# First cross attention rebuilt: head pairs in the scores, wide exponentials, probabilities turned in blocks of 103, row sums from a column of ones; FFN weight sums moved into attention 0

### What does this kernel compute?

```python
x = x + _L0_attn_ref(_layernorm(x), ...)
x = x + _L0_xattn_ref(_layernorm(x), ctx_1024, ctx_1024, mask_BxS2_if1, Wq, Wk, Wv, Wo)
x = x + _L0_ffn_ref(_layernorm(x), ...)
...
# _L0_xattn_ref, 16 heads of 32, 77 keys
Q, K, V = proj(query, Wq), proj(key, Wk), proj(value, Wv)
scores = einsum('bhqd,bhkd->bhqk', Q, K) / sqrt(32)
scores = where(mask == 0 or causal, -inf, scores)
attn = softmax(scores, axis=-1)
out = einsum('bhqk,bhkd->bhqd', attn, V)
return out.reshape(B, Nq, 512) @ Wo
...
# in _L0_ffn_ref
def weight_quant(w):
    scale = 1.0 / clip(mean(abs(w)), 1e-5)
    return clip(round(w * scale), -1, 1) / scale
```

### Which lines change?

Keys: a chunk's operand is now 128 x 154, with two blocks of 77 columns in each 64-row half; the scores of eight heads come from four matmuls of 64 rows by 154 columns, two per half, each half into a bank of its own. Except for tile 0, the mask is added from a single row. VectorE takes the maximum over eight heads and subtracts it into `probs`; ScalarE takes one exponential over 616 columns. Probabilities are left undivided. Each group of four heads (308 columns) is turned in three blocks of 103 columns (the last one overlaps) and multiplied with a block matrix of values, 103 x 132, that carries a column of ones per head; the sums come out beside the result, `combine` divides, and the result is transposed by four more transposes (`turn_a`). The block matrix is filled by small transfers in attention 0. The rows of the output projection weight are permuted on the host to match the new order of heads.

The normalisations of the tiles and of the early FFN tiles, the quantising pass and the scaling of the FFN weights go from VectorE to ScalarE; of the weight rounding VectorE keeps one pass and GpSimd one. The eight absolute-value passes over the FFN weights move from the first four iterations of cross attention to the last ones of attention 0. The order of stages is new on all engines, and `AHEAD` is 9 instead of 10.

```diff
...
+            sp.wait_ge(values_zero, 1)
+            sp.wait_ge(v_kept, 1)
+            source = v_ones.rearrange("k (q c r n) d -> k q c r n d", q=2, c=2, r=2)
+            for m, j, k, first, count in SEGMENTS:
+                c, n = divmod(j, 2)
+                for q in range(2):
+                    sp.dma_start(x0.values[first:first + count, 2 * q:2 * q + 2, m, j * (DK + 1):(j + 1) * (DK + 1)],
+                                 source[k:k + count, q, c, :, n]).then_inc(x0.values_in, 16)
+            sp.wait_ge(x0.values_in, 2 * len(SEGMENTS) * 16)
...
-                        nc.scalar.activation(x0.keys[r, :, g * K:(g + 1) * K],
+                        nc.scalar.activation(x0.keys[r, :, g % 2 * K:(g % 2 + 1) * K],
                                              psG[r, 0:DC * K].rearrange("p (j k) -> p j k", j=DC),
                                              ACT.Copy, scale=float(DK) ** -0.5).then_inc(k_kept, 1)
                 if t == CONTEXT_AT + 1:
                     act.wait_ge(v_psum, 1)
-                    nc.scalar.copy(x0.values[:].rearrange("k h n -> k (h n)"), psG[0:K]).then_inc(v_kept, 1)
+                    act.wait_ge(ones_made, 1)
+                    nc.scalar.copy(v_ones[:, :, 0:DK], psG[0:K].rearrange("k (h n) -> k h n", h=H)).then_inc(v_kept, 1)
...
+            def weight_sums(t, p):
+                for u in range(2 * (t - SUMS_AT), 2 * (t - SUMS_AT) + 2) if t >= SUMS_AT else ():
+                    act.wait_ge(ffn_in[u // 4], 64)
+                    if u:
+                        act.wait_ge(x0.summed, u)
+                    nc.scalar.activation(ffn.ternary(1), ffn.raw(u), ACT.Abs,
+                                         accum_out=x0.sums[:, u // 4, u % 4:u % 4 + 1]).then_inc(x0.summed, 1)
+            run_stages(act, [(1, high_x), (0, high_weights), (2, square_sums), (2, context), (2, weight_sums)])
...
+GROUPS = 4
+BLOCKS = 3
+ROWS = 103
+STARTS = (0, ROWS, HC * K - ROWS)
+SEGMENTS = tuple((m, j, k, first, count) for m, j, k, first, count in (
+    (0, 0, 0, 0, K), (0, 1, 0, K, ROWS - K), (1, 1, ROWS - K, 0, 2 * K - ROWS), (1, 2, 0, 2 * K - ROWS, 2 * ROWS - 2 * K),
+    (2, 2, 2 * ROWS - 2 * K, 2 * ROWS - STARTS[2], 3 * K - 2 * ROWS), (2, 3, 0, ROWS - K, K)))
...
-        self.keys = ph.sb("keys", [P, DC, HC * K])
-        self.values = ph.sb("values", [K, H, DK])
+        self.keys = ph.sb("keys", [P, DC, 2 * K])
+        self.values = ph.sb("values", [ROWS, GROUPS, BLOCKS, HC * (DK + 1)])
+        self.values_in = ph.sem("values_in")
+        self.sums = ph.sb("sums", [P, 2, 4])
+        self.summed = ph.sem("summed")
...
+        psS = ps[:, 2:4, 0:HC * K]
+        psP = lambda g: ps[0:ROWS, 4 + g % 2, 0:BLOCKS * P]
+        psO = ps[:, 6:8, 0:2 * HC * (DK + 1)]
+        psO_heads = psO.rearrange("t q (n k) -> t q n k", k=DK + 1)
...
-                nc.gpsimd.tensor_tensor(moved[:, p], q_hat[:, t], gf[:], ALU.mult).then_inc(moved_ready, 1)
+                nc.gpsimd.tensor_tensor(q_hat[:, t], q_hat[:, t], gf[:], ALU.mult).then_inc(moved_ready, 1)
...
+            def integers_of_weights(u):
+                pool.wait_ge(clipped, u + 1)
+                nc.gpsimd.tensor_scalar(ffn.ternary(u), ffn.raw(u), -1.0, 1.0, ALU.max, ALU.mult).then_inc(w_ready, 1)
...
+            run_stages(pool, [(0, move), (0, layernorm_scale), (2, chunk(integers_of_weights)), (AHEAD + 1, early(roots))])
...
-            def normalise(t, p):
-                reached(dve, rstd_ready, t)
-                freed(dve, xnT_psum, t)
-                nc.vector.tensor_scalar(xn[:, p, :], x[:, t], mv[:, p, 0:1], rstd[:, p:p + 1],
-                                        ALU.subtract, ALU.mult).then_inc(xn_ready, 1)
...
-            def tops(chunks):
-                def stage(t, p):
-                    for j in chunks:
...
-                return stage
+            def shift(q, t, p):
+                reached(dve, scores, t, q + 1, 2)
+                eight = slice(8 * q, 8 * q + 8)
+                masked = psS.rearrange("t r (n k) -> t r n k", n=HC)
+                nc.vector.tensor_reduce(top[:, p, eight].rearrange("t (r n) -> t r n", r=2), masked, AX_X,
+                                        ALU.max).then_inc(top_ready, 1)
+                reached(dve, top_ready, t, q + 1, 2)
+                freed(dve, pT_psum, t, GROUPS, GROUPS)
+                nc.vector.tensor_tensor(probs[:, p, 2 * q:2 * q + 2].rearrange("t r (n k) -> t r n k", n=HC), masked,
+                                        top[:, p, eight].rearrange("t (r n) -> t r n", r=2).unsqueeze(3)
+                                        .to_broadcast([P, 2, HC, K]), ALU.subtract).then_inc(shifted, 1)
+            def combine(t, p):
+                reached(dve, mixed, t, GROUPS, GROUPS)
+                nc.vector.reciprocal(inv[:, p].rearrange("t (q n) -> t q n", q=2), psO_heads[:, :, :, DK]).then_inc(inv_ready, 1)
+                reached(dve, inv_ready, t)
+                freed(dve, aT_psum, t, back=1)
+                nc.vector.tensor_tensor(a[:].rearrange("t (q n k) -> t q n k", q=2, k=DK), psO_heads[:, :, :, 0:DK],
+                                        inv[:, p].rearrange("t (q n) -> t q n", q=2).unsqueeze(3)
+                                        .to_broadcast([P, 2, H // 2, DK]), ALU.mult).then_inc(a_ready, 1)
...
-            def round_weights(t, p):
-                u = t - MEAN_AT - 1
-                if 0 <= u < FFN_CHUNKS:
-                    n, part = u // 4, ffn.raw(u)
-                    if u == 0:
-                        dve.wait_ge(w_inv_ready, 1)
-                    nc.vector.tensor_scalar(part, part, w_inv[:, n:n + 1], 1.0, ALU.mult, ALU.min).then_inc(clipped, 1)
-                    dve.wait_ge(clipped, u + 1)
-                    nc.vector.tensor_scalar(part, part, -1.0, ROUND, ALU.max, ALU.add).then_inc(scaled, 1)
+            def weight_sum():
+                dve.wait_ge(x0.summed, FFN_CHUNKS)
+                nc.vector.tensor_reduce(sum1[:], x0.sums[:], AX_X, ALU.add).then_inc(sum_ready, 1)
+            def weight_means():
+                dve.wait_ge(sum_psum, 1)
+                nc.vector.tensor_scalar(mean[:], psW, 1.0 / (D * F), 1e-5, ALU.mult, ALU.max).then_inc(mean_ready, 1)
+                dve.wait_ge(mean_ready, 1)
+                nc.vector.reciprocal(w_inv[:], mean[:]).then_inc(w_inv_ready, 1)
+                nc.vector.tensor_scalar(ffn.unit[:], mean[:], 1.0 / 127.0, None, ALU.mult).then_inc(unit_ready, 1)
+            def clip_weights(u):
+                dve.wait_ge(scaled, u + 1)
+                nc.vector.tensor_scalar(ffn.raw(u), ffn.raw(u), -ROUND, 1.0, ALU.add, ALU.min).then_inc(clipped, 1)
...
-            run_stages(dve, [(1, low_xn), (2, tops([0, 1])), (0, weight_means), (1, round_weights),
-                             (AHEAD, early(new_statistics)), (AHEAD + 2, early(new_normalise)),
-                             (AHEAD, early(new_mean_and_variance)), (AHEAD + 2, early(peak)),
-                             (AHEAD + 2, early(quantise)), (4, residual), (0, statistics),
-                             (2, tops([2, 3])), (0, normalise), (2, divide(0)), (2, divide(1)), (3, low_a)])
+            run_stages(dve, [(4, combine), (3, of(1, shift)), (4, low_a), (0, statistics), (0, once(weight_sum)),
+                             (2, of(0, shift)), (4, residual), (1, low_xn), (1, once(weight_means)), (2, chunk(clip_weights)),
+                             (AHEAD, early(new_statistics)), (AHEAD, early(new_mean_and_variance)),
+                             (AHEAD + 2, early(peak)), (AHEAD + 2, early(factor))])
...
+            def normalise(t, p):
+                reached(act, rs_ready, t, 4, 4)
+                freed(act, xnT_psum, t)
+                nc.scalar.activation(xn[:, p, :], x[:, t], ACT.Identity, scale=rs[:, p, 1:2],
+                                     bias=rs[:, p, 3:4]).then_inc(xn_ready, 1)
...
-            def exponentials(chunks):
-                def stage(t, p):
-                    for j in chunks:
...
-                return stage
+            def exponentials(q, t, p):
+                reached(act, shifted, t, q + 1, 2)
+                nc.scalar.activation(probs[:, p, 2 * q:2 * q + 2], probs[:, p, 2 * q:2 * q + 2], ACT.Exp).then_inc(exp_ready, 1)
...
-            def keep_pT(chunks):
-                def stage(t, p):
-                    for g in chunks:
...
-                return stage
+            def keep_pT(q, t, p):
+                for g in (2 * q, 2 * q + 1):
+                    reached(act, pT_psum, t, g + 1, GROUPS)
+                    if q == 0:
+                        freed(act, mixed, t, g + 3, GROUPS, back=1)
+                    else:
+                        reached(act, mixed, t, g - 1, GROUPS)
+                    nc.scalar.copy(pT[:, g % 2], psP(g)).then_inc(pT_ready, 1)
...
+            def scale_weights(u):
+                if u == 0:
+                    act.wait_ge(w_inv_ready, 1)
+                n = u // 4
```

(211 more changed lines are left out.)

98 lines of the change are left out of this document (25 added, 73 removed).

### What does the profiler show before the change?

The page is one execution under the profiler, slowest core; times in us unless marked ns, Lnnn a source line. Parts: engine busy times, 40 slices in busy tenths (PEclk is TensorE's granted clock), DMA queues, the critical chain, the costliest instruction groups (busy, mean ns, idle before and its releaser), DMA issues. The chain is left out here.

```text
span 1107.5 us, 25000 instructions; the slowest of 8 cores (1100.5 to 1107.5 us)
## 1 busy us (share of the span) xinstructions
PE 976.1 (88%) x9707; PEld 656.5 (59%) x9707; DVE 760.2 (69%) x1565; ACT 649.0 (59%) x1422; POOL 364.7 (33%) x635
## 2 busy tenths in 40 slices
PE   3999985899988957988868999999999985999996
PEld 1454434666655623444437868777778764577885
DVE  4435425679999736798936888888888883556553
ACT  3334327877656727997956666766656632327663
POOL 2433432113334306688741022232232132342000
PEclk9999997999999978998998999999999996899999
DMA  8500900000000032000001000010000000614550
GB/s 263 161 2 4 301 0 1 1 2 2 1 2 2 2 112 89 1 1 1 1 17 68 2 2 3 2 40 3 2 2 3 2 2 5 212 39 145 187 167 36
DMA packets 13454, 52.24 MB, mean 47 GB/s; under 512 B 2635, under 2 KB 2891, under 8 KB 10008
## 3 DMA queue, kind: packets, MB, share of 16 engines
q1 hardware_dynamic: 12904, 47.49, 13.2%
q10 hardware_dynamic: 432, 3.15, 1.0%
HBM read 49.58 MB, written 1.05 MB: 46 GB/s over the span
## 5 line engine op out<-in xcount | busy, mean ns | idle before, releaser
L643 ACT ACTIVATE x_probs<-x_banks,x_ntop 128x77 f32<-128x77 f32 x256 | 79.2, 336 | 21.3 <-DVE x_ntop L525 21.3
L1115 PE MATMUL f_banks<-store_store,f_qhT 128*128 128x512 bf16 x256 | 59.5, 387 | 2.3 <-DVE all_x L1026 1.5
L1105 PE MATMUL f_banks<-store_first,f_qxT 128*128 128x512 bf16 x128 | 41.4, 407 | 22.6 <-ACT f_qxT L1041 22.6
L2255 DVE TENSOR_TENSOR store_store<-store_store 128x1024 bf16<-128x1024 f32 x30 | 37.2, 1240 | 27.9 <-ACT store_store L2333 27.8
L643 ACT ACTIVATION_READ_ACCUMULATOR x_probs<-x_banks,x_ntop 128x1 f32 x256 | 55.3, 216 | 0.0
L990 DVE SCALAR_TENSOR_TENSOR f_hid<-f_banks,store_scale,f_b 128x512 f32<-128x512 f32 x64 | 45.4, 746 | 13.3 <-DMA f_b<-in_b_f 8.5
L1850 PE MATMUL a_banks<-a_xh,store_wh 128*128 128x128 bf16 x512 | 50.5, 222 | 3.2 <-ACT a_v L1684 1.8
L2585 PE MATMUL l_banks<-all_x,store_store 128*128 128x256 bf16 x384 | 48.4, 277 | 4.2 <-DVE all_x L2311 3.2
L1850 PE MATMUL a_banks<-a_xl,store_wh 128*128 128x128 bf16 x512 | 50.2, 221 | 0.0
L1850 PE MATMUL a_banks<-a_xh,store_wl 128*128 128x128 bf16 x512 | 50.2, 221 | 0.0
L346 PE MATMUL a_banks<-a_wh,a_xh 128*128 128x512 bf16 x192 | 50.2, 384 | 0.0
(11 more groups left out here) (416 smaller groups left out, 2927.3 us busy)
## 6 DMA issues: line engine op xcount, KB each, us to landing
store_store<-in_w_f SPq DMA_DIRECT2D x32, 512.0 KB, 4.2
store_store<-in_w_f SPq DMA_DIRECT2D x8, 1024.0 KB, 17.4
all_x<-in_x SPq DMA_DIRECT2D x16, 256.0 KB, 3.2
store_store<-in_w_x SPq DMA_DIRECT2D x4, 1024.0 KB, 9.0
store_store<-in_w_a ACTq DMA_DIRECT2D x3, 1024.0 KB, 12.2
store_store<-in_w_x0q SPq DMA_DIRECT2D x1, 1024.0 KB, 8.2
store_store<-in_w_x0k SPq DMA_DIRECT2D x1, 1024.0 KB, 11.2
store_store<-in_w_x0v SPq DMA_DIRECT2D x1, 1024.0 KB, 12.9
```

Source lines behind the costliest of these rows:

```text
L643: e = nc.scalar.activation(probs[:, p, h], psS(j)[:, n], ACT.Exp, bias=ntop[:, p, h:h + 1], accum_out=total[:, p, h:h + 1])
L1105: mm = nc.tensor.matmul(psH(n), qxT[:, p, c, :], ffn.up(c)[:, n * D:(n + 1) * D], start=c == 0, stop=c == DC - 1)
L1115: mm = nc.tensor.matmul(psY, qhT[:, p, c, :], ffn.down(c), start=c == 0, stop=c == FC - 1)
L2255: nc.vector.tensor_tensor(wl[:, r].rearrange("p w c t -> p (w c t)"), raw[:, r], wh[:, r].rearrange("p w c t -> p (w c t)"), ALU.subtract) ...
```

### What were the times without the change?

| what | value |
| --- | --- |
| time, median of 3 | 1111.63 us |
| profiled execution: time, span of its slowest core | 1109.29 us, 1107.5 us |
| TensorE busy | 976.1 us (88%) |
| VectorE busy | 760.2 us (69%) |
| ScalarE busy | 649.0 us (59%) |
| GpSimd busy | 364.7 us (33%) |
| first and last residual of cross attention 0 start at | 211.0 and 400.9 us |
| granted clock of the eight cores in the profiled execution | 0.953 to 0.959 |

### What happened to the run time?

The edit cost 4.2% of the run time.

The kernel after takes 1158.63 us against 1111.61 us, a ratio of 1.0417 with a 95% interval of 1.0389 to 1.0445. The ratios leave out disturbed executions, in which some cores had a lower granted clock; the undisturbed ones of the kernel after have a median of 1157.55 us. The profiled execution has a span of 1154.2 us on its slowest core, against 1107.5 us.

The account below looks back on a forecast made before the run. Cross attention 0 was taken as bound by TensorE, in its middle stretch by VectorE, and at the start by ScalarE's weight passes. Savings of 10 us middle, 10 start and 2 rest make 22 us, giving 1090 us, range 1074 to 1106.

Parts of the forecast that it names:

- the middle stretch falls back to TensorE's pace: Cross attention 0, 260 to 360 us: VectorE's relief takes a tile from 13.4 to about 12 us, saving 10 us.
- The price of the mixing: Cross attention 0, TensorE: 12 float32 matmuls of 132 columns a tile cost 3.5 us against 1.6 before.
- idle time and mask work: Cross attention 0 tiles: about as much of these removed as the net +0.6 us of TensorE work added.
- The 64-row halves of the scores: Cross attention 0, TensorE: if they run side by side, the score halves from 2.7 to 1.4 us a tile.
- the strongest against the forecast: Cross attention 0: halves don't overlap, a tile costs 14.1 us, kernel 1123 us; slower overall had chance 0.09.
- The start: First four iterations of cross attention 0: moving eight ScalarE weight passes, 15.4 us, to attention 0 saves a credited 10 us.
- Removed work: Cross attention 0, ScalarE: 256 narrow exponentials, 79.2 us, and their accumulator reads give way to 32 wide ones.
- the old pace of the middle stretch: Cross attention 0, 260 to 360 us, kernel before: VectorE, busy 96%, sets 13.4 us a tile.

### Why was the prediction wrong?

The forecast was 1090 us, faster; the kernel takes 1158.6 us, 4.2% more.

- **The step that failed: "the middle stretch falls back to TensorE's pace", about 12 us a tile.** The middle stretch is the iterations of cross attention 0 in which the rounding of the FFN weights runs along. The step weighed what VectorE gives up and ScalarE takes over, and priced nothing on GpSimd, whose pass over the FFN weights changed from (add, multiply) to (max, multiply). This is the main cause, and half of the loss: the pass takes 7.08 us instead of 1.90 us for 128 x 2048 elements, and stands in a loop with the next tile's move, statistics and normalisation and the next chunk's scaling and clip. The loop repeats every 16.81 us in eight iterations. With the addition put back and both clips on VectorE, the pass takes 1.90 us, the period 13.76 us, and the kernel goes from 1.0417 to 1.0204 of before, some 24 us. The Trainium skill, "GPSIMD Engine Reference", section "Engine selection", has elementwise maximum beside add and multiply, and one-input operations "roughly line-rate". The addition's 1.90 us comes near VectorE's 1.23 us for a pass of as many columns, which agrees roughly; the maximum's 7.08 us does not, and the measurement decides.
- **The other half is the rebuilt pipeline.** The copy of a tile's queries stood on ScalarE behind an exponential that waits for VectorE's shift. Put first, it brought the period from 13.76 to 13.23 us and the kernel from 1.0204 to 1.0112. TensorE is then busy 12.46 of 13.23 us. With two of three blocks of the mixing left out, the period is 12.65 us and the ratio 0.9995. So these eight matmuls a tile cost about 1.2 points, and a kernel that leaves them out is no faster than the old form: the pace of about 12 us a tile that was forecast was reached in none of these kernels while weight chunks were scaled.
- **The price of the mixing was right, the conclusion from it was not.** Forecast was 3.5 us a tile for multiplying the probabilities with the padded value blocks, and this group has 54.6 / 16 = 3.4 us. The prediction set this against idle time and mask work that the new order was to remove; the new order brought waits of its own.
- **The 64-row halves of the scores do run side by side.** The prediction left open whether the two halves of TensorE's rows overlap. One after the other, at the old form's time per column, they would have kept the old 43.9 us, 2.7 us a tile (an estimate); the group fell to 26.7 us, 1.7 us a tile where 1.4 was forecast. So the loss did not come by the way that was named as the strongest against the forecast. The Trainium skill, "TensorEngine Tiling (Array Packing)", section "Key Properties", says that different tiles can load and multiply in parallel; the trace agrees.
- **The start: 10 us forecast for moving the weight sums (eight passes of ScalarE) out of the first tiles.** Moved alone in the kernel before, the weight sums bring 7.5 us. In the kernel after, none of it shows: from the first addition to the first residual it takes 222.04 - 170.50 = 51.5 us, against 42.1 us before, since the first slow passes lie in it; with the fast pass it is still 44.6 us (216.50 - 171.85), and why is not isolated.
- **Removed work that bounded nothing.** ScalarE's exponentials fell by 56 us, and the wide ones then wait 102.5 us for VectorE's subtraction of the maximum. Less busy time did not turn into a shorter period.
- **A busy share that was in part a wait.** The prediction took VectorE, busy 96%, as what set the old pace of the middle stretch, "13.4 us" (its own records give 100 x 124 / 916 = 13.5). There VectorE's normalisation takes 2.1 us beside GpSimd's short pass, and 0.55 us without it. So about 1.6 us a tile of VectorE's busy time was waiting on GpSimd, which the prediction did not see, and with the slow pass put into the old program the same operation took 7.24 us and the kernel 57 us more.

### What carries over to other kernels?

Price every changed operation on every engine, also when only the ALU operation differs and the shape stays; a clip can move to another engine if its bounds are shifted by the rounding constant. In a software pipeline follow one tile around the in-order queues, with what stands ahead of it on each engine: the length of that loop, not the largest busy share, is the period. A wide, cheap pass at the end of an iteration is in the loop as soon as the next tile's first step stands behind it on the same engine. Before busy time is read as work, compare an operation's duration with its shortest instance: the difference can be a wait.

### What did the runs show of the hardware?

- GpSimd's tensor-scalar pass over 128 x 2048 float32 with bfloat16 output took 1.90 us as (add, multiply) and 7.08 us as (max, multiply), in two different programs. The constants and the values read differed with the form.
- A VectorE tensor-scalar operation from and to SBUF, 0.54 us alone, took 7.24 us when it started 0.12 us after GpSimd's 7.08 us pass, and 2.12 us when it started 0.06 us after the 1.90 us pass. The group's 16 instructions took 25.2 us in the kernel before and 66.5 us with the slow pass. VectorE's subtraction from PSUM, which ran during the slow pass at 245.65 us in the kernel after, kept its 0.80 us. The Trainium skill, "SBUF — State Buffer", section "SBUF: two separate sides", calls the pair of ports that the two engines share "an **exclusive lock**, not a bandwidth split". The trace agrees: the operation ends 0.3 us after GpSimd's. It is a likely reason, not tried by itself, that the slow pass cost 57 us in the kernel before, which normalises on VectorE, and 24 us in the kernel after, where ScalarE does it.
- TensorE's granted clock was 0.89 in the stretch with 16.81 us a tile, in which it was busy 104 of 127 us, and 0.97 with the fast pass, busy 116 of 127 us. In the kernel after, from 242.3 to 245.3 us, the granted clock was 0.50, the level of 1.2 GHz, after TensorE had waited 1.61 us for VectorE until 241.63 us; records of four query matmuls took 0.63 us there and 0.39 us at full clock. How much of the loss passed through the clock was not tried.

```profile
240.00:241.60 1.60, 0.02 (x2) 0.00 (x0) 0.69 (x1) 1.60 (x3) 0.00 (x0) 1.00 0.00 0
...
242.30:245.30 3.00, 3.00 (x31) 3.00 (x30) 2.47 (x4) 0.46 (x1) 1.19 (x1) 0.50 0.00 0
```
